# Score products of two heads in the two halves of TensorE's rows

## What was changed

The three parts are interleaved: row 4i + r holds part r of row i of a pair, so that the first head's rows lie in partitions 0 to 63 and the second head's in 64 to 127. Each half has its own mask row (3) and maximum row (63, 127). Queries are no longer doubled. Each score product of a pair becomes two products, one for each half of the rows, written to two different banks. The shifted products go from 192 of 256 columns to 384 of 128 columns. The order of heads in the banks follows. The values have two homes (`j % 2`), and in the second layer the context's value product of the next job moves ahead, to behind its query projection. For the first job the keys are taken from PSUM by VectorE with the mask added, and the queries by ScalarE; GpSimd clears `hid_hi`, `hid_lo`, two slots of `k_stack` and one home of the values at the start.

```diff
-MASK_ROW, MAX_ROW = 96, 97
+HALF = P // 2
+MASK_ROW, MAX_ROW = 3, HALF - 1
...
+        order += [("V", j + 1, 0)] if more and layer(j) == 1 else []
...
-        q_hi = sb("q_hi", [P, 2, C, T], F32R)
-        q_lo = sb("q_lo", [P, 2, C, T], F32R)
+        q_hi = sb("q_hi", [P, C, T], F32R)
+        q_lo = sb("q_lo", [P, C, T], F32R)
...
-        q_stack = sb("q_stack", [P, 4, 2, C, T], F32R)
+        q_stack = sb("q_stack", [P, 4, C, T], F32R)
...
-        v_ones = sb("v_ones", [P, 2, 2, H, 32])
+        v_ones = sb("v_ones", [P, 2, 2, 2, H, 32])
...
-                        sp.dma_start(stack[32 * r:32 * r + 32, p].bitcast(F32), part[32 * p:32 * p + 32].bitcast(F32)).then_inc(done, 16)
+                        sp.dma_start(stack[r:P:4, p].bitcast(F32), part[32 * p:32 * p + 32].bitcast(F32)).then_inc(done, 16)
...
-                    for k, p in enumerate(pairs):
-                        for e in range(2):
-                            at = (2 * k + e) * n * P
-                            mm = pe.matmul(bank[:, at:at + n * P], q_stack[rows_, p, e, c, cols],
-                                           k_stack[rows_, slots, p, c, cols], start=True, stop=True)
-                    mm.then_inc(full, 1)
+                    upper, upper_full = take_bank("S", j, b, i)
+                    lower, lower_full = take_bank("S", j, b, i + 1)
+                    for k, p in enumerate(pairs):
+                        at = slice(k * n * P, (k + 1) * n * P)
+                        mm_upper = pe.matmul(upper[:, at], q_stack[0:MAX_ROW, p, c, cols],
+                                             k_stack[0:MAX_ROW, slots, p, c, cols], start=True, stop=True)
+                        mm_lower = pe.matmul(lower[:, at], q_stack[HALF:HALF + MAX_ROW, p, c, cols],
+                                             k_stack[HALF:HALF + MAX_ROW, slots, p, c, cols], start=True, stop=True)
+                    mm_upper.then_inc(upper_full, 1)
+                    mm_lower.then_inc(lower_full, 1)
...
-                for i in range(first, last):
-                    quad, s = i // n, i % n
-                    bank, full = take_bank("ST", j, b, i)
-                    for k in range(2):
-                        p = 2 * (quad % 2) + k
-                        mm = pe.matmul(bank[:, k * T:k * T + T], k_stack[0:MAX_ROW + 1, 0 if s else ctx_slot(j), p, quad // 2, cols],
-                                       q_stack[0:MAX_ROW + 1, p, :, quad // 2, cols], start=True, stop=True)
-                    mm.then_inc(full, 1)
+                for i in range(first, last, 2):
+                    _, s, c = burst_place(j, i)
+                    slot = 0 if s else ctx_slot(j)
+                    upper, upper_full = take_bank("ST", j, b, i)
+                    lower, lower_full = take_bank("ST", j, b, i + 1)
+                    for p in range(4):
+                        at = slice(p * P, p * P + P)
+                        mm_upper = pe.matmul(upper[:, at], k_stack[0:HALF, slot, p, c, cols],
+                                             q_stack[0:HALF, p, c, cols], start=True, stop=True)
+                        mm_lower = pe.matmul(lower[:, at], k_stack[HALF:P, slot, p, c, cols],
+                                             q_stack[HALF:P, p, c, cols], start=True, stop=True)
+                    mm_upper.then_inc(upper_full, 1)
+                    mm_lower.then_inc(lower_full, 1)
...
+                if more and layer(j) == 1:
+                    values(j + 1, 0)
...
-                if two:
+                if two and layer(j) == 0:
                     values(j + 1, 0)
...
-                for e in range(2):
-                    nc.vector.tensor_scalar(q_hi[:, e], q_raw[:], vec[:, V_PARITY + e:V_PARITY + e + 1], None, ALU.mult).then_inc(q_split, 1)
-                dve.wait_ge(q_split, 4 * j - 2)
-                for e in range(2):
-                    nc.vector.scalar_tensor_tensor(q_lo[:, e], q_raw[:], vec[:, V_PARITY + e:V_PARITY + e + 1],
-                                                   q_hi[:, e].bitcast(F32), ALU.mult, ALU.subtract).then_inc(q_split, 1)
+                nc.vector.tensor_copy(q_hi[:], q_raw[:]).then_inc(q_split, 1)
+                dve.wait_ge(q_split, 2 * j - 1)
+                nc.vector.tensor_tensor(q_lo[:], q_raw[:], q_hi[:].bitcast(F32), ALU.subtract).then_inc(q_split, 1)
...
```

More of the change, by code:

```diff
@@ L63, in k_bursts_before, with burst_place @@
     return sum(sources(i) for i in range(j))
+def burst_place(j, i):
+    n = sources(j)
+    return i % 2, i // 2 % n, i // (2 * n)
 def latents_before(j):
@@ L109, in burst_order @@
         order += [("H1", j - 1, 1)] if j > 0 and not early else []
-        order += [("V", j + 1, 0)] if two else []
+        order += [("V", j + 1, 0)] if two and layer(j) == 0 else []
         order += [("TOT", j)]
@@ L330, in stack_queries @@
                     for p in range(4):
-                        sp.dma_start(q_stack[32:64, p].bitcast(F32), q_lo[32 * p:32 * p + 32].bitcast(F32)).then_inc(q_stacked, 16)
+                        sp.dma_start(q_stack[1:P:4, p].bitcast(F32), q_lo[32 * p:32 * p + 32].bitcast(F32)).then_inc(q_stacked, 16)
             def stack_latents(j):
@@ L347, in _ @@
             load_x(1)
+            first_masks()
             load_weights(3, W_RING)
-            stack_context(0)
             load_ctx(1)
@@ L459, in values, with scores @@
             def values(j, s):
+                if s == 0:
+                    pe.wait_ge(ctx_split, j + 1)
                 wait_weights((0 if layer(j) == 0 else FIRST_L1) + WV + 1)
                 tokens(("V", j, s), 4 * layer(j) + WV, *((in_hi, in_lo) if s else (ctx_hi, ctx_lo)))
-            def scores(j, b, half, only=None):
+            def scores(j, b, half):
                 n = sources(j)
[L466 to L470, removed]
+                if j > 0 and b == 0 and half == 0:
+                    pe.wait_ge(q_stacked, 16 * (12 * j - 8))
+                    pe.wait_ge(second_queries, 16 * 8)
+                    pe.wait_ge(ctx_stacked, 16 * 14 * j)
                     if n == 2:
-                        pe.wait_ge(zeros_set, 1)
                         pe.wait_ge(latents_stacked, 16 * 4 * latents_before(j + 1))
@@ new lines, in scores @@
+                for i in range(half * n * QUADS // 2, (half + 1) * n * QUADS // 2, 2):
+                    c = i // (2 * n)
+                    pairs = range(4) if n == 1 else range(i % 4, i % 4 + 2)
+                    if j == 0 and b == 0:
+                        for h in range(2):
+                            wait_drained(pe, "MK", c, h)
+                            wait_drained(pe, "MQ", c, h)
+                    upper, upper_full = take_bank("S", j, b, i)
+                    lower, lower_full = take_bank("S", j, b, i + 1)
+                    for k, p in enumerate(pairs):
+                        at = slice(k * n * P, (k + 1) * n * P)
[5 more added lines that the diff above has]
+                    mm_lower.then_inc(lower_full, 1)
@@ L523, in weigh @@
                 for i in range(first, last):
[L524 removed]
+                    e, s, c = burst_place(j, i)
                     wait_drained(pe, "ST", j, b, i)
@@ L531, in weigh @@
                     slot = exp_number[j, b, i] % PT_RING
+                    quad = 2 * c + e
                     for h in range(4):
                         mm = pe.matmul(o_bank[32 * h:32 * h + 32, quad * P:quad * P + P],
-                                       v_ones[:, b, s, 4 * quad + h, :], probs[:, slot, h * P:h * P + P],
-                                       start=s == 0, stop=s == n - 1)
+                                       v_ones[:, j % 2, b, s, 8 * c + 2 * h + e, :], probs[:, slot, h * P:h * P + P],
+                                       start=i == 0, stop=s == n - 1, skip_group_check=True)
                     if i == QUADS * n - 1:
@@ L666, in move_keys, with move_queries @@
                 for k in range(2):
-                    dst = bank[0:96, k * T:k * T + T]
-                    pe.matmul(dst, select[:, 2 * h + k, 0:96], k_hi[:, 0, c, :], start=True, stop=False)
-                    mm = pe.matmul(dst, select[:, 2 * h + k, 128:224], k_lo[:, 0, c, :], start=False, stop=True)
+                    dst = bank[:, k * T:k * T + T]
+                    pe.matmul(dst, keys_from[:, 0, 2 * h + k].rearrange("p i r -> p (i r)"), k_hi[:, 0, c, :], start=True, stop=False)
+                    mm = pe.matmul(dst, keys_from[:, 1, 2 * h + k].rearrange("p i r -> p (i r)"), k_lo[:, 0, c, :], start=False, stop=True)
                 mm.then_inc(full, 1)
-            def move_queries(c, p):
-                bank, full = take_bank("MQ", c, p)
-                pe.wait_ge(first_split, 4 * (c + 1))
-                for e in range(2):
-                    dst = bank[0:96, e * T:e * T + T]
-                    pe.matmul(dst, select[:, p, 32:128], q_hi[:, e, c, :], start=True, stop=False)
```

(86 more changed lines are left out.)

142 lines of the change are left out of this document (59 added, 83 removed).

## The program it belongs to

```python
# layer 0 (x: 8 x 128 x 256, encoder: 8 x 128 x 256)
q, k, v = ln(x) @ q_w + q_b, enc @ k_w + k_b, enc @ v_w + v_b      # 16 heads of 16
attn = softmax(where(mask, q @ k.T / 4, min))
hidden = (attn @ v) @ cproj_w + cproj_b + x
x = hidden + gelu(ln(hidden) @ fc_w + fc_b) @ proj_w + proj_b
# layer 1 (latents: x of layer 0; 256 keys: 128 of the context, 128 of the latents)
h = concat([enc, latents]); q = latents @ q_w + q_b; k, v = h @ kv_w + kv_b
attn = softmax(where(mask, q @ k.T / 16, -inf))
o = (attn @ v) @ out_w + out_b + latents
out = gelu(rmsnorm(o) @ mlp_w1 + mlp_b1) @ mlp_w2 + mlp_b2 + latents
```

## Baseline

| | before |
|---|---|
| median of 3 runs | 304.66 us (303.98 to 305.3) |
| profiled execution, its own time | 306.74 us |
| its span | 304.9 us |
| PE busy (matmul) | 281.8 us, 92% |
| PEld busy (weight load) | 258.2 us, 85% |
| DVE busy | 213.6 us, 70% |
| ACT busy | 185.1 us, 61% |
| POOL busy | 113.3 us, 37% |
| chain that ended last | PE 55%, issue 13%, DVE 11%, POOL 7%, ACT 6%, DMA 5% |

### Profiler output for the unedited kernel

How to read it: one execution, slowest core, us unless ns; L and a number is a source line. 1 busy time by engine, 2 the same in 40 slices (tenths; PEclk the granted TensorE clock), 3 DMA queues, 4 the chain that set the end, 5 groups by cost and what they waited for, 6 DMA issues and landing times.

```text
span 304.9 us, 7275 instructions
## 1 busy us (share of the span) xinstructions
PE 281.8 (92%) x2745; PEld 258.2 (85%) x2745; DVE 213.6 (70%) x424; ACT 185.1 (61%) x360; POOL 113.3 (37%) x147
## 2 busy tenths in 40 slices
PE   4899799879998999999999999999898999989896
PEld 3898598569977998999979998789896899867896
DVE  7888767885687668559864598996885259742653
ACT  4668525862979196728497297964846634675341
POOL 8024455500575154504425134974342502220400
PEclk9999689999999999999999999999998899999999
DMA  6931384239513782582136611367013381010011
GB/s 190 300 134 37 86 224 145 52 77 207 155 46 81 174 260 46 140 209 56 31 83 159 154 37 36 73 186 187 11 37 74 86 217 45 1 38 2 0 37 35
DMA packets 18162, 31.62 MB, mean 104 GB/s; under 512 B 4802, under 2 KB 7498, under 8 KB 18122
## 3 DMA queue, kind: packets, MB, share of 16 engines
q1 hardware_dynamic: 15936, 27.80, 34.5%
q0 software_dynamic: 2016, 3.33, 4.1%
q10 hardware_dynamic: 176, 0.03, 0.1%
HBM read 10.19 MB, written 1.05 MB: 37 GB/s over the span
## 4 chain that ended last, share of the span: by engine, by line
PE 55%; issue 13%; DVE 11%; POOL 7%; ACT 6%; DMA 5%; ACTq 0%; POOLq 0%; DVEq 0%
PE bank L399 24%; PE mlp_bank L399 9%; PE o_bank L533 5%; PE bank L517 5%; DMA q_stack<-neg_maxT 4%; DVE neg_max L1162 4%; PE bank L498 3%; PE bank L436 3%; DVE k_lo L1146 2%; ACT probs L896 2%; PE bank L576 2%; POOL x_sb L1398 1%; POOL q_stack L1423 1%; POOL y_lo L1367 1%; DVE w_lo L1058 1%
## 5 line engine op out<-in xcount | busy, mean ns | idle before, releaser
L1162 DVE TENSOR_REDUCE neg_max<-bank 128x2 f32<-128x512 f32 (+1 forms) x96 | 59.9, 683 | 8.7 <-PE bank L498 8.1
L916 ACT ACTIVATE gelu_raw<-bank,vec 128x256 f32<-128x256 f32 x64 | 26.9, 471 | 50.6 <-PE bank L399 50.1
L896 ACT ACTIVATE probs<-bank 128x512 f32<-128x512 f32 x64 | 33.6, 604 | 10.0 <-PE bank L517 8.2
L517 PE MATMUL bank<-q_stack,k_stack 98*128 98x256 f32 x192 | 32.9, 306 | 6.3 <-DMA q_stack<-neg_maxT 4.4
L399 PE MATMUL bank<-y_hi,w_hi 128*128 128x256 f32 x128 | 37.5, 293 | 0.0
L517 PEld LDWEIGHTS bank<-q_stack,k_stack 98*128 98x128 f32 x192 | 26.5, 199 | 11.9 <-DMA q_stack<-neg_maxT 5.9
L498 PE MATMUL bank<-k_stack,q_stack 97*128 97x128 f32 (+1 forms) x256 | 35.5, 282 | 0.9 <-ACT turned L833 0.4
L399 PE MATMUL bank<-y_lo,w_hi 128*128 128x256 f32 x128 | 36.2, 283 | 0.0
L399 PE MATMUL bank<-y_hi,w_lo 128*128 128x256 f32 x128 | 36.2, 282 | 0.0
L399 PE MATMUL mlp_bank<-w_hi,hid_hi 128*128 128x256 f32 x120 | 34.9, 291 | 1.2 <-DVE hid_lo L1234 1.2
L533 PE MATMUL o_bank<-probs,v_ones 128*32 128x128 f32 x768 | 32.6, 291 | 1.7 <-ACT probs L896 1.2
(11 more groups left out here) (148 smaller groups left out, 741.6 us busy)
## 6 DMA issues: line engine op xcount, KB each, us to landing
w_raw<-weights SPq DMA_DIRECT2D x24, 256.0 KB, 4.8
q_stack<-q_hi SPq DMA_DIRECT2D x48, 128.0 KB, 2.7
k_stack<-k_hi SPq DMA_DIRECT2D x72, 64.0 KB, 2.0
q_stack<-q_lo SPq DMA_DIRECT2D x28, 128.0 KB, 3.1
ctx_raw<-ctxT SPq DMA_DIRECT2D x8, 256.0 KB, 2.7
k_stack<-k_lo SPq DMA_DIRECT2D x28, 64.0 KB
x_sb<-x SPq DMA_DIRECT2D x4, 256.0 KB, 6.4
q_stack<-q_hi POOLq DMA_DIRECT2D x8, 128.0 KB, 3.3
```

Of the source, the lines that this page charges most:

```text
L517: mm = pe.matmul(bank[:, k * T:k * T + T], k_stack[0:MAX_ROW + 1, 0 if s else ctx_slot(j), p, quad // 2, cols], q_stack[0:MAX_ROW + 1, p, ...
L896: nc.scalar.activation(probs[:, m % PT_RING, :], bank[:], ACT.Exp, scale=scale).then_inc(drained("ST", j, b, i), 1)
L916: nc.scalar.activation(gelu_raw[:, i % 2, f, :], bank[:, f * T:f * T + T], ACT.Gelu_apprx_tanh, bias=col(layer(j), V_FCB, 2 * i + f)).then ...
L1162: nc.vector.tensor_reduce(neg_max[:, b, first:first + 2 * heads - 1:2], bank[:].rearrange("p (h n) -> p h n", h=heads), AX.X, ALU.max, neg ...
```

## Expected

The prediction took TensorE to bound the kernel (busy 281.8 of 304.9 us). Its sum was 304.7 - 9 (TensorE's gain at the end) - 1 (VectorE on the path) = 295 us, 8 times in 10 between 286 and 308.

## On the chip

The edit cost 1.9% of the run time.

The changed kernel takes 311.55 us (median of 4 runs, 309.08 to 312.28) beside 304.98 us before (4 runs, 303.98 to 308.36): the ratio over all these runs is 1.0188, 95% interval 1.0146 to 1.0229. It is slower by 1.9%. (The two medians alone give 1.0215; one of the four runs of before was long.)

A forecast was written before the change was run, and what follows sets the result against it.

The forecast's parts named there:

- The two halves run side by side, a pair each 105 ns: Score products: both array halves load and multiply together; maxima products take 14.4 us instead of 28.8, shifted 20.2 instead of 25.3.
- the rival by which the halves' loads go one after another: Score products: serial weight loads, shifted products 40.3 us instead of 25.3, 3 us given back, 317 us; slower had 0.20.
- TensorE then gains about 19.5 us, half of which reaches the end: Score products as pairs save TensorE about 19.5 us; some 9 us expected at the end, second-layer reductions limiting it.
- a little: Cost expected on TensorE for every change between half arrays and the whole one; no size of its own was given.
- the first kind: The 256 score products for the maxima, 28.8 us before; expected as 128 pairs in 14.4 us.
- The moved value product fills the waiting: Second-layer score stretch: the moved product fills the wait for VectorE's reductions; counted within the 9 us.
- The new clears at the start are hidden: Start of the kernel: the new memory clears were taken as hidden, with no term in the sum.
- VectorE's 20 us less are mostly off the path: VectorE loses masked halves: 14 q_lo, 24 us in all, become 7 plain subtractions; most of it off the path.
- the 1 us that was taken for the path between the first two jobs: Between the first two jobs, where VectorE's masked halves were on the path: 1 us saved.

## Looking back

### Why the prediction was wrong

295 us were forecast, with faster at 72%; the kernel took 311.55 us and is 1.9% slower. The main cause of the loss is the start: VectorE made the second job's input statistics six microseconds later than before, TensorE waited 2.09 us for them and then ran at the lower of its two clocks for some 7 us. With these statistics put back to their old place in VectorE's order, and nothing else, the kernel takes 307.39 us, 4.2 of the 6.6 us less. The rest is the coupling of banks in pairs together with the new place of the value product in the second layer: with these put back as well it takes 305.14 us, the time of before (ratio 1.0005, 0.9968 to 1.0041). That is the kernel with the three put back, which keeps the half arrays. Of the gain that was forecast nothing is seen even there: TensorE saves only a small part of the 19.5 us that the sum gave it, because the changes between half arrays and the whole one take most of what the pairs give.

- *The two halves run side by side, a pair each 105 ns.* Right: pairs start together and follow each other after 0.11 us; the rival by which the halves' loads go one after another (317 us) is refuted, though its time was the nearer one. The Trainium skill says the same in TensorEngine Tiling (Array Packing), Key Properties: different tiles can load and multiply in parallel; the trace agrees, with starts mostly 0 to 0.04 us apart.
- *TensorE then gains about 19.5 us, half of which reaches the end.* This is the term of the sum that failed. It counts every product at the pace inside a run of pairs and leaves each change to half arrays and back at "a little". The changes take most of the gain. For eight products of the first kind, from the turn in front of them to the second whole product behind them, TensorE takes 1.02 us instead of 1.12: 0.10 us saved where the pace alone gives 0.42. For the shifted products between whole products nothing is saved. In job 5 it takes 0.96 us before from the first of them to the turn behind them,

```profile
188.83 1.12 PE L517 MATMUL bank<-q_stack,k_stack 98*128 98x256 f32 x8
189.79 0.27 PE L505 MATMUL bank<-ident_sb,neg_max 128*16 128x128 f32 x1
```

  and 1.04 us after:

```profile
196.10 0.32 PE L530 MATMUL bank<-q_stack,k_stack 64*128 64x128 f32 x1
...
197.14 0.28 PE L516 MATMUL bank<-ident_sb,neg_max 128*16 128x128 f32 x1
```

  Between products for the attention output, where 0.20 us passed on either side before the change too, four shifted products take 0.88 us with both sides, and the four pairs that replace them 0.80 us. An estimate from the runs of score products after 70 us that are free of waits in both kernels: seven runs of eight of the first kind save 0.58 us together, and twelve shifted runs, thirteen times four products, 0.16 us. For all 32 times eight and 48 times four that makes some 3 us in place of 19.5. TensorE's busy time goes the same way: it is 281.6 us beside 281.8, and some 24 us at the lower clock instead of 10 explain 7 us of the missing difference at most.
- *What is left of the gain does not reach the end.* In the second layer VectorE's reductions set the pace: eight in a row take 4.98 us before and 4.87 with the three put back, and from the hidden transposes to the turn it is 5.91 and 6.00 us. In the first layer the second two reductions of a batch begin 3.17 us behind the turn instead of 3.02. Where two banks are filled at once, the first is full no earlier than before (first reduction 0.70 us behind the first product, 0.68 before), and the second only waits. That TensorE's time counts there, issuing the products for the maxima twice shows: it adds some 14.7 us of products without further changes and costs 11.9 us. The Trainium skill, TensorEngine Tiling (Array Packing), PSUM Bottleneck, warns that tiling speeds up TensorE but not the emptying of its banks; the reductions' 1.29 us for two banks, the same before and after, agree. Behind the shifted products ScalarE's sixteen exponentials and the copy between them take 9.02 us in job 5 before (189.27 to 198.29) and 9.09 us after (196.79 to 205.88), nearly without a gap, so a faster TensorE would gain little there.
- *The moved value product fills the waiting.* Wrong. It stands ahead of the turn of the maxima, and the turn comes later for it; where it was taken away, TensorE then stands idle for 0.93 us until VectorE has normalised the attention output. Put back alone it changes nothing measurable (311.40 us), and handing the banks over one at a time, alone, brings 0.9 us at most (310.69 us). Each hides the other: the reductions' gap of 0.49 us ends before the value product does. Hidden transposes to turn of the maxima take 7.14 us in job 5, 6.58 and 7.04 with one of them back, 6.00 with both, 5.91 before the change.
- *The new clears at the start are hidden.* Wrong as a statement: the first transposes come at 8.02 us instead of 6.83, because two of VectorE's operations take 2.14 us instead of 0.73 while GpSimd clears. How much of the end this is stays open: moving the clears made these operations short again, but other work was hit in their place, and the time stayed at 307.74 us. With the statistics, the value product and the single banks put back, the first transposes are still as late (8.08 us), and yet the first maxima are turned at 23.61 us, as before (23.60).
- *What the prediction didn't look at.* VectorE took over the copies of the first keys from ScalarE, and the second job's statistics ended up behind all four of them, at 18.67 us instead of 12.54.
- *VectorE's 20 us less are mostly off the path.* Nothing speaks against it: VectorE is busy for 194.3 us instead of 213.6, and the kernel with the three put back, which keeps this, is no faster than before. No run put the masked halves back alone, and the 1 us that was taken for the path between the first two jobs is not seen.

Three things stay open. The two parts of the second layer were not tried each on its own with the start put back. No run removed the changes between half arrays and the whole one; that they take the gain is read from the starts of the products. And the kernel with all three put back runs at the lower clock from 60 to 65 us (0.50) and part of the time from 45 to 60 us, where before has 1.00. In the first 70 us that is some 10 us more at the lower clock than before, which could hide a gain of 5 us at most there (an estimate: half of these 10 us).

### What to carry to other kernels

When whole products are cut into halves that run side by side, count the places where TensorE changes between half arrays and the whole one: here a change in front of and behind eight products took three quarters of what the pairs saved. Fewer, longer runs of pairs would pay it less often. Look also at when the consumer's first input is ready, not at when the last one is: two row tiles that fill two banks together deliver the first bank no earlier than one whole array that fills them in turn. An order of calls that changes on one engine at the start of a kernel deserves a term of its own in the sum, with the question which in-order engine will stand waiting for the call that was put last. Two changes that hide each other should be tried together as well as alone.

### What the runs showed of the hardware

Going from products on the whole array to pairs on its halves, and back, took time: where the trace shows no wait, a pair started 0.20 to 0.21 us behind a whole product (195.89 to 196.10 us) or behind a transpose (85.90 to 86.11 us), where before the change a score product started after 0.12 and 0.03 us. Behind the last pair a whole product started after 0.20 to 0.21 us and the next one 0.22 us later; whole products of 256 columns follow each other after 0.12 us.

Program order between the halves didn't matter: with four products of one half issued ahead of the other half's four, sixteen took 1.10 us, as long as interleaved ones (1.04 us), while products of one half follow each other after 0.11 us.

GpSimd's clears held up some of VectorE's operations and not others. VectorE in the changed kernel,

```profile
5.82 2.14 DVE L1101 TENSOR_SCALAR x_norm<-x_sb,moments_in,rstd_in 128x256 f32<-128x256 f32 x2
...
8.49 0.68 DVE L1107 TENSOR_TENSOR ctx_lo<-ctx_raw,ctx_hi 128x512 fp32r<-128x512 f32 x1
9.09 1.53 DVE L1072 CAST w_hi<-w_raw 128x512 fp32r<-128x512 f32 x1
```

and GpSimd beside it:

```profile
5.69 1.81 POOL L1453 MEMSET k_stack<- 128x2048 f32 x1
...
8.52 1.82 POOL L1453 MEMSET k_stack<- 128x2048 f32 x1
```

The cast (0.43 us before the change) ends 0.28 us after the clear does, at 10.62 and 10.34 us, and the pair of x_norm 0.46 us after it, at 7.96 and 7.50 us; the subtraction ctx_lo ran at its usual 0.68 us while the second clear had begun. The Trainium skill, SBUF — State Buffer, Who interferes with whom, on the port pair that VectorE and GpSimd share, calls it an exclusive lock that is held for a whole instruction, taken by VectorE's operations in a 2-port mode; an operation with two inputs in SBUF contends only with GpSimd operations that read. The long cast beside the unharmed subtraction agrees with it; in which mode the cast ran, no run shows.
